# A gated delta-rule attention layer with a routed feed-forward: the chunk's triangular inverse is built as a matrix and applied once

**Profiler page.** How to read it: one execution, slowest core, us unless ns; L and a number is a source line. 1 busy time by engine, 2 the same in 40 slices (tenths; PEclk the granted TensorE clock), 3 DMA queues, 4 the chain that set the end, 5 groups by cost and what they waited for, 6 DMA issues and landing times.

```text
span 5511.5 us, 45127 instructions; the slowest of 8 cores (5487.2 to 5511.5 us)
## 1 busy us (share of the span) xinstructions
PE 3355.0 (61%) x13629; PEld 1385.9 (25%) x13808; DVE 1319.5 (24%) x3903; ACT 889.5 (16%) x2336; POOL 227.8 (4%) x287
## 2 busy tenths in 40 slices
PE   4453444444444444444473488888888888888886
PEld 0111111111111111111121433333333333333332
DVE  1304333333333333333424300000000000000000
ACT  1021111111111111111101011111111111111110
POOL 0000000000000000000000000000000100010000
PEclk8675555555555555555586599899999999999998
DMA  2100000000000000010010177777777777767776
GB/s 65 10 6 1 1 1 1 1 0 1 0 1 1 1 1 1 1 61 1 1 14 0 16 108 112 116 115 119 118 108 122 122 122 122 114 108 115 116 121 145
DMA packets 225817, 301.19 MB, mean 55 GB/s; under 512 B 25480, under 2 KB 156960, under 8 KB 222512
## 3 DMA queue, kind: packets, MB, share of 16 engines
q0 software_dynamic: 218928, 272.87, 32.2%
q1 hardware_dynamic: 6656, 25.43, 1.3%
HBM read 562.73 MB, written 8.39 MB: 104 GB/s over the span
## 4 chain that ended last, share of the span: by engine, by line
PE 46%; DMA 19%; DVE 14%; issue 11%; ACT 7%; DVEq 2%; ACTq 1%; POOLq 0%; SPq 0%; POOL 0%
PE pq L263 45%; DMA big<-we 17%; DVE qibt L705 4%; ACT qbt L715 3%; PE pq L269 1%; ACT pbt L718 1%; DVEq L95 1%; ACTq L95 1%; DVE vvt L696 1%; DVE otm L728 1%; DVE vvt L684 1%; DVE big L642 1%; DVE pbt L666 1%; DVE big L415 1%; DVE big L412 1%
## 5 line engine op out<-in xcount | busy, mean ns | idle before, releaser
L263 PE MATMUL pq<-big 128*128 128x512 bf16 (+2 forms) x8425 | 2010.1, 393 | 363.8 <-DMA big<-we 332.0
L263 PEld LDWEIGHTS pq<-big 128*128 128x128 bf16 (+1 forms) x8592 | 842.4, 101 | 1550.9 <-issue 747.8
L873 ACT ACTIVATE big<-pq,be1c_sb 128x512 bf16<-128x512 f32 x512 | 351.7, 687 | 1890.4 <-PE pq L263 1888.2
L910 DVE TENSOR_TENSOR big<-pq,mrep 128x512 f32<-128x512 f32 x128 | 88.5, 691 | 2139.6 <-PE pq L263 2124.5
L263 PE MATMUL pq<-qbt,pbt 128*128 128x128 bf16 x768 | 203.1, 264 | 369.6 <-ACT pbt L718 369.5
L263 PE MATMUL pq<-vvt,qibt 128*128 128x128 bf16 x896 | 267.8, 299 | 254.4 <-DVE vvt L684 184.6
L696 DVE CAST vvt<-pq 128x128 bf16<-128x128 f32 x896 | 261.5, 292 | 507.6 <-PE pq L263 507.6
L263 PE MATMUL pq<-pbt,qbt 128*128 128x128 bf16 x640 | 169.3, 264 | 350.4 <-DVE qibt L705 350.4
L715 ACT CAST qbt<-pq 128x128 bf16<-128x128 f32 x640 | 169.8, 265 | 1065.4 <-PE pq L263 1065.4
L705 DVE TENSOR_TENSOR qibt<-pq,sb_c_identb 128x128 bf16<-128x128 f32 x768 | 223.1, 290 | 351.8 <-PE pq L263 350.5
L263 PE MATMUL pq<-big,sb_c_selrow 8*128 8x512 f32 (+1 forms) x224 | 228.7, 1129 | 120.8 <-DVE big L412 67.0
(11 more groups left out here) (121 smaller groups left out, 1712.3 us busy)
## 6 DMA issues: line engine op xcount, KB each, us to landing
big<-we POOLq DMA_DIRECT2D x256, 1024.0 KB, 9.9
big<-xT SPq DMA_DIRECT2D x2, 8192.0 KB, 29.8
out<-big SPq DMA_DIRECT2D x1, 8192.0 KB, 21.3
wstr<-wwT POOLq DMA_DIRECT2D x8, 256.0 KB, 4.5
wstr<-woT POOLq DMA_DIRECT2D x8, 256.0 KB, 4.5
sb_c_selrow<-c_selrow SPq DMA_DIRECT2D x19, 4.0 KB
sb_c_headsel<-c_headsel SPq DMA_DIRECT2D x8, 4.0 KB, 1.6
big<-c_maskb POOLq DMA_DIRECT2D x1, 96.0 KB, 14.8
```

The lines of the kernel that those rows point to most:

```text
L263: nc.tensor.matmul(d, l, r, start=s1, stop=s2),
L873: nc.scalar.activation(h1m_sl(fc_, 0, TS), pb_[:, 0:TS], AF.Relu, bias=be1c_sb[:, fc_:fc_ + 1]),
L910: vop(lambda nc, eng, jc_=jc: nc.vector.tensor_mul(tmpF[:, 0:TS], pk[jc_][:, 0:TS], mrep[:, 0:TS]), reads=(PKR[jc], "mrep"), writes=("stat ...
```

**Starting point.**

| what | value |
|---|---|
| time, median of 3 runs (lowest to highest) | 5514.22 us (5511.59 to 5529.6) |
| the profiled execution's own time; its span on the slowest core | 5513.07 us; 5511.5 us |
| spans of the eight cores | 5487.2 to 5511.5 us |
| granted TensorE clock, 850 to 1500 us and 3000 to 5500 us | 0.50; 0.91 |
| PE, DVE, ACT busy, 850 to 1500 us | 275.32, 250.55, 118.69 of 650 us |
| first squaring of a chunk starts (chunk at 1505.6 us) | 1508.30 us |
| `KwS` and `KS` matmuls of that chunk (two, together) | start 1506.78 us, 0.37 us |
| loads of `xT`, two of 8192.0 KB | median 29.8 us from issue to landing |
| `wstr` matmul 128x512 of the output projection | 451 ns mean, x500 |

**Reference program.**

```python
M = jnp.einsum('bhnid,bhnjd->bhnij', wk_beta, wk) * L_mask
M = jnp.where(strict_lower, M, jnp.float32(0.0))
A = solve_triangular(eye + M, jnp.broadcast_to(eye, M.shape), lower=True)
v = A @ v
wk_cumdecay = A @ (wk_beta * dec_exp)
def step(S, inp):              # one chunk after another, in each head
    attn = jnp.einsum('bhid,bhjd->bhij', rk_i, wk_i) * L_i
    v_new = v_i - wkcd_i @ S
    o_i = rk_i * jnp.exp(dec_i)[..., None] @ S + attn @ v_new
    S_new = S * jnp.exp(dec_i[..., -1])[..., None, None] + jnp.einsum('bhcd,bhce->bhde', wk_i * dw, v_new)
```

**Patch.** The inverse (less the identity) is now built as a matrix `atb` beside the squarings and applied to `vvt` once, at the end. Each of six rounds squares Q, moves it, squares P, moves it, multiplies the new P with `atb` and adds the old `atb` and the new Q to it in two VectorE operations. `atb` lies in `big0` in place of the tile `qibt`; so the load of `xT` at the end of the loop now also waits for the last users of `atb`.

```diff
--- before.py
+++ after.py
@@ -204,7 +204,6 @@
         vvt = _st.enter_context(nc.sbuf_tensor("vvt", [128, 2, 128], BF16))
         qbt = _st.enter_context(nc.sbuf_tensor("qbt", [128, 4, 128], BF16))
         pbt = _st.enter_context(nc.sbuf_tensor("pbt", [128, 4, 128], BF16))
-        qibt = _st.enter_context(nc.sbuf_tensor("qibt", [128, 4, 128], BF16))
         wgba_sb = _st.enter_context(nc.sbuf_tensor("wgba_sb", [128, KC, 24], BF16))
         brr_sb = _st.enter_context(nc.sbuf_tensor("brr_sb", [128, 4], F32))
         mrep = _st.enter_context(nc.sbuf_tensor("mrep", [128, 512], BF16))
@@ -302,6 +301,8 @@
         def oT_sl(kc, lo, hi):
             return b3[:, kc * T + lo: kc * T + hi]
         tmp_sq = b3f[:, 0:T]
+        atb = big0.ap().bitcast(BF16)[:, 0:512].rearrange(
+            "p (s c) -> p s c", s=4)
         tmpA = b3f[:, TF:TF + 512]
         tmpF = b3f[:, 4 * TF:4 * TF + 512]
         def t1(lo=0, hi=None):
@@ -670,9 +671,11 @@
                     nc.vector.scalar_tensor_tensor(
                         qbt[:, s], pG_[:, 0:128], -1.0, L2q, ALU.mult, ALU.mult),
                     reads=(pGr, "Lz"), writes=("Q%d" % QS,), tag="negMT")
-                vop(lambda nc, eng, s=QS: nc.vector.tensor_add(
-                    qibt[:, s], qbt[:, s], c_identb[:]),
-                    reads=("Q%d" % QS, "c_identb"), writes=("QI%d" % QS,), tag="QI0")
+                at_extra = ("rows",) if (h == 0 and n == 0) else ()
+                vop(lambda nc, eng, s=QS: nc.vector.tensor_copy(
+                    atb[:, s], qbt[:, s]),
+                    reads=("Q%d" % QS,),
+                    writes=("AT%d" % QS,) + at_extra, tag="BT0")
                 vop(lambda nc, eng, L3q=Lq(3), pG_=pG: nc.vector.tensor_mul(
                     attm[:], pG_[:, 128:256], L3q),
                     reads=(pGr, "Lz"), writes=("attm",), tag="attnTm")
@@ -688,37 +691,45 @@
                     nc.vector.tensor_tensor(kwdw[:], pT_[:, 64:128].bitcast(BF16),
                                             c1, ALU.mult),
                     reads=(pTr, "tscl"), writes=("kwdw",), tag="kwdw")
-                for m in range(NINV):
-                    cur, nxt = m % 2, 1 - m % 2
-                    mm(pk[4][:, 0:128], qibt[:, QS + cur], vvt[:, cur],
-                       True, True, reads=("QI%d" % (QS + cur), "vv%d" % cur),
-                       writes=(PKR[4],), tag="apply")
-                    vop(lambda nc, eng, nx=nxt: nc.vector.tensor_copy(
-                        vvt[:, nx], pk[4][:, 0:128]),
-                        reads=(PKR[4],), writes=("vv%d" % nxt,), tag="vv_ev")
-                    if m < NINV - 1:
-                        mm(pT[:, 128:256], pbt[:, QS + cur], qbt[:, QS + cur],
-                           True, True,
-                           reads=("P%d" % (QS + cur), "Q%d" % (QS + cur)),
-                           writes=(pTr,), tag="Qsq")
-                        vop(lambda nc, eng, nx=nxt, pT_=pT, s=QS:
-                            nc.vector.tensor_add(
-                                qibt[:, s + nx], pT_[:, 128:256], c_identb[:]),
-                            reads=(pTr, "c_identb"), writes=("QI%d" % (QS + nxt),),
-                            tag="QIev")
-                        if m < NINV - 2:
-                            mm(pT[:, 256:384], qbt[:, QS + cur], pbt[:, QS + cur],
-                               True, True,
-                               reads=("P%d" % (QS + cur), "Q%d" % (QS + cur)),
-                               writes=(pTr,), tag="Psq")
-                            sop(lambda nc, eng, nx=nxt, pT_=pT, s=QS:
-                                nc.scalar.copy(qbt[:, s + nx], pT_[:, 128:256]),
-                                reads=(pTr,), writes=("Q%d" % (QS + nxt),), tag="Qev")
-                            sop(lambda nc, eng, nx=nxt, pT_=pT, s=QS:
-                                nc.scalar.copy(pbt[:, s + nx], pT_[:, 256:384]),
-                                reads=(pTr,), writes=("P%d" % (QS + nxt),), tag="Pev")
-                vfin = "vv%d" % (NINV % 2)
-                vfin_ap = vvt[:, NINV % 2]
+                for i in range(NINV - 1):
+                    cur, nxt = i % 2, 1 - i % 2
+                    mm(pT[:, 128:256], pbt[:, QS + cur], qbt[:, QS + cur],
+                       True, True,
+                       reads=("P%d" % (QS + cur), "Q%d" % (QS + cur)),
+                       writes=(pTr,), tag="Qsq")
+                    sop(lambda nc, eng, nx=nxt, pT_=pT, s=QS:
+                        nc.scalar.copy(qbt[:, s + nx], pT_[:, 128:256]),
+                        reads=(pTr,), writes=("Q%d" % (QS + nxt),), tag="Qev")
+                    mm(pT[:, 256:384], qbt[:, QS + cur], pbt[:, QS + cur],
+                       True, True,
+                       reads=("P%d" % (QS + cur), "Q%d" % (QS + cur)),
+                       writes=(pTr,), tag="Psq")
+                    sop(lambda nc, eng, nx=nxt, pT_=pT, s=QS:
+                        nc.scalar.copy(pbt[:, s + nx], pT_[:, 256:384]),
+                        reads=(pTr,), writes=("P%d" % (QS + nxt),), tag="Pev")
+                    mm(pT[:, 384:512], pbt[:, QS + nxt], atb[:, QS + cur],
+                       True, True,
+                       reads=("P%d" % (QS + nxt), "AT%d" % (QS + cur)),
+                       writes=(pTr,), tag="BTapply")
+                    vop(lambda nc, eng, nx=nxt, pT_=pT, s=QS:
+                        nc.vector.tensor_add(
+                            atb[:, s + nx], pT_[:, 384:512], atb[:, s + (1 - nx)]),
+                        reads=(pTr, "AT%d" % (QS + cur)),
+                        writes=("AT%d" % (QS + nxt),), tag="BTadd1")
+                    vop(lambda nc, eng, nx=nxt, s=QS:
+                        nc.vector.tensor_add(
+                            atb[:, s + nx], atb[:, s + nx], qbt[:, s + nx]),
+                        reads=("AT%d" % (QS + nxt), "Q%d" % (QS + nxt)),
+                        writes=("AT%d" % (QS + nxt),), tag="BTadd2")
+                btfin = "AT%d" % (QS + (NINV - 1) % 2)
+                btfin_ap = atb[:, QS + (NINV - 1) % 2]
+                mm(pk[4][:, 0:128], btfin_ap, vvt[:, 0], True, True,
+                   reads=(btfin, "vv0"), writes=(PKR[4],), tag="vnew")
+                vop(lambda nc, eng: nc.vector.tensor_add(
+                    vvt[:, 1], pk[4][:, 0:128], vvt[:, 0]),
+                    reads=(PKR[4], "vv0"), writes=("vv1",), tag="vnew_ev")
+                vfin = "vv1"
+                vfin_ap = vvt[:, 1]
                 mm(pk[7][:, 0:128], attm[:], vfin_ap, True, True,
                    reads=("attm", vfin), writes=(PKR[7],), tag="o2")
                 vop(lambda nc, eng, c1=tscl_colb(h, n, 6): nc.vector.tensor_tensor(
@@ -744,7 +755,7 @@
                     reads=("S",), writes=("Sbfr",), tag="Sbf")
 
         sdma(b0.rearrange("p (c t) -> p c t", c=8), dr["xT"].rearrange("(c p) t -> p c t", p=128),
-             reads=(), writes=("x2", "rows", "xT"), tag="ld_x2")
+             reads=(), writes=("x2", "rows", "xT", "AT0", "AT1", "AT2", "AT3"), tag="ld_x2")
         for jc in range(KC):
             buf = 0
             gdma(wst[:, buf], dr["woT"].rearrange("(k p) j -> p k j", p=128)
```

**Effect.** The edit cost 13.0% of the run time.

The kernel takes 6236.4 us (median of 9 runs, 6213.93 to 6255.02) against 5515.69 us before, a ratio of 1.1301 with a 95% interval of 1.1281 to 1.1322: 721 us or 13% slower. In one more execution of the changed kernel, of 6356.92 us, the four cores of one die had a mean granted clock of 0.65 where the other four had 0.70; executions of this kind are left out of every ratio.

The account below looks back on a forecast made before the run. Bound by a chain of short operations handing over between engines, not by TensorE or VectorE: 5514 us before + 636 (4.97 us in each of 128 chunks) + 22 (load of xT) = 6172 us, range 6090 to 6230 us.

Parts of the forecast that it names:

- A round costs 2.37 us, since it becomes one row of six hops; there are six rounds: Chunk loop: all three matmuls of a round write bank pT, so a round goes from 1.75 to 2.37 us.
- From the last squaring to the matmul that uses the result (o2) 3.49 us in place of 1.62: End of a chunk: BTadd2 no longer hides, vnew and its move take 0.81 us; 3.49 us, before 1.62.
- The head of a chunk stays: Start of a chunk: unchanged, as the first squaring still waits for kwdw, the last VectorE reader of pT.
- The removed applications give nothing: Chunk loop: the removed applications were off the path, so dropping them gains nothing.
- The load of xT adds 22 us: Behind the last chunk: the 8 MB load, hidden under the last head before, now starts there; about 22 us more.
- The way to not slower: the products overlap the squarings, and the first squaring starts sooner: Chunk loop: four-hop rounds of 1.56 us, 0.3 us less a chunk, about 5500 us; faster 0.01, within 0.3% 0.01.
- The early start: Head of a chunk, in the way to not slower: first squaring starts 1.2 us sooner, right behind KS.

**Why the prediction was wrong in its range and right in its mechanism.**

The forecast was 6172 us, between 6090 and 6230 us, and the kernel took 6236.4 us, 6 us above the range. Direction and mechanism held. The forecast was 658 us of the 721 us measured.

**Main cause of the measured time.** The chunk loop is a chain of short operations that hand over between TensorE, ScalarE and VectorE, and a chunk grew from 14.78 to 20.41 us, 5.63 us in each of 128 chunks or 721 us. (That the whole kernel grew by just as much is chance: the last paragraph of this part.) The largest part is the shared PSUM bank: squaring of Q, squaring of P and the new product all write it, so that the next squaring waits for the add that reads the product. With the product alone put in another bank the loop fell by 3.49 us a chunk and the kernel to 5785 us. With the order of two waits alone changed it fell by 0.80 us a chunk. With both changed, and a tile of its own for the inverse, 1.31 us a chunk were left, the price of the form itself.

- *A round costs 2.37 us, since it becomes one row of six hops; there are six rounds.* The row is as said, and the first round was 2.35 us. Rounds two to six were 2.50 us. This is the step that failed: each hop was priced by a hop of the kernel before that waits for one engine, but the product needs ScalarE and VectorE, and the move of Q needs TensorE and VectorE. VectorE's part was long done, yet its wait stood behind the blocking one and cost 0.05 us on ScalarE and 0.11 us on TensorE. The forecast put this second wait at nothing, without a reason. With these two waits in the other order and nothing else changed, the round fell to 2.34 us and the kernel to 6140 us, 96 us less. These 96 us are the term that was left out; with it the forecast is 6268 us, 32 us above the measured time. Some 10 of the 32 us lie in the loop, where a round without the second waits measured 2.34 us and not 2.37; the others lie behind it (the last paragraph of this part). The Trainium skill ("Perfetto Trace Analysis", section "Identifying Dependency Chains") says that an instruction which waits on several engines may get further waiting instructions ahead of it; the trace agrees, with two waiting pieces ahead of the move of Q (0.02 us each and 0.04 us behind each) and one ahead of the move of P.
- *From the last squaring to the matmul that uses the result (o2) 3.49 us in place of 1.62.* Measured 3.69 us: 0.13 us more for the same second waits, and 0.08 us since the second add started 0.45 us behind the first, where 0.37 us was taken from a pair of VectorE operations without another engine; the second add also has a wait for ScalarE's move of Q, long done, behind its drain. In the chain of core 5 that is 0.02 us and 0.04 us behind it, where the pair of before has the drain alone; no run takes this wait away. Even with the bank, the waits and the tile all mended, 3.59 us remained against 1.61 us, and the kernel took 5657 us (5645 us without one longer run). That is the price of the form: the last factor must be squared, moved, multiplied in, added twice and only then applied, nine hops in place of four.
- *The head of a chunk stays.* It went from 4.41 to 4.37 us. The first squaring still waits for VectorE's last reader of the bank, the operation that makes `kwdw`.
- *The removed applications give nothing.* It fits: in the trace of before they lie beside the squarings, and the head of a chunk, which had one too, got only 0.04 us shorter. No run removes them alone.
- *The load of xT adds 22 us.* From the last chunk to the first ReLU it took 23.1 us more on core 4. With the inverse in its own tile the wait of 24.5 us was gone and that stretch was back at 416 to 419 us on six cores.
- *The way to not slower: the products overlap the squarings, and the first squaring starts sooner.* The overlap is what the separate bank brought. It was barred by the bank in the kernel as changed, and even with it the kernel stayed 4.7% above before. The early start stayed barred: with the product in another bank, too, the first squaring waited for the operation that makes `kwdw` in each of the 128 chunks (206.0 us in all).

Is the wait for the bank only a matter of names? The Trainium skill ("PSUM — Partial Sum Buffer", section "PSUM bank collisions raise a hardware error") asks that accesses of different engines be kept apart by bank and 32-partition quadrant and not by address. The quarters of `pT` share both, so by that page the wait could not simply be dropped, only the bank changed. No run here took the wait away within one bank, and that stays untested.

Where the parts and the whole meet: 5.63 x 128 + 23 = 744 us were added up to the first ReLU, and the executions with a profile grew by 742 us (5513.07 to 6255.02). The median grew by 721 us only, since the changed kernel's profiled execution was 19 us above its median. In that execution the experts' stretch took 2334 to 2346 us on cores 0 to 3, at a granted clock of 0.91 to 0.92, and 2297 to 2311 us on cores 4 to 7, at 0.95 to 0.96. What stays open is that at 0.95 to 0.96 the same code took 2322 to 2337 us in the kernel before. In the trace with all three edits it took 2285 to 2307 us. No run isolates this.

**What to carry to other kernels.**

In a chain of small operations, count hand-overs and not work: write down for each operation which engine it truly waits for and which buffer name makes it wait, and give a product that is not needed by the next step its own PSUM bank. If an instruction must wait for two engines, put the wait that is long fulfilled first and the one that blocks last; here that alone was worth 96 us. Collecting factors into one matrix saves applications but puts the whole collection behind the last factor; where the applications were hidden, that is only a longer end.

**What the runs showed of the hardware that was not expected.**

A fulfilled wait is not free when it comes after the blocking one: 0.05 us on ScalarE and 0.11 us on TensorE, 640 times each, made 96 us of 6236 (101 us in the trace's loop).

In the changed kernel's profiled execution cores 0 to 3 had a lower mean granted clock than cores 4 to 7 (0.682 to 0.684 against 0.697 to 0.701). Part of what that cost was taken back by shorter waits for weights. The group of the experts' matmuls on core 0 and on core 5 of the changed kernel (busy, mean ns | idle before, releasers):

```profile
L262 PE MATMUL pq<-big 128*128 128x512 bf16 (+2 forms) x8592 | 2091.1, 403 | 283.2 <-DMA big<-we 254.8 <-ACT mrep L894 17.2 <-ACT big L884 10.7
```

```profile
L262 PE MATMUL pq<-big 128*128 128x512 bf16 (+2 forms) x8592 | 2001.2, 390 | 328.4 <-DMA big<-we 310.4 <-ACT mrep L894 17.4
```

On core 0 the matmuls were busy for 90 us more, and TensorE waited 56 us less for the weights' DMA.
